# Shared expert units on 64-row halves of the array, with a third plane of inputs copied on chip

**Trace summary.** How to read it: one execution, slowest core, us unless ns; L and a number is a source line. 1 busy time by engine, 2 the same in 40 slices (tenths; PEclk the granted TensorE clock), 3 DMA queues, 4 the chain that set the end, 5 groups by cost and what they waited for, 6 DMA issues and landing times.

```text
span 765.1 us, 17114 instructions
## 1 busy us (share of the span) xinstructions
PE 731.7 (96%) x6954; PEld 521.1 (68%) x6954; DVE 300.7 (39%) x804; ACT 239.2 (31%) x515; POOL 213.8 (28%) x284
## 2 busy tenths in 40 slices
PE   8999898999998899899999999999999999999996
PEld 7447565666676666657646664588889789888554
DVE  1346566566546726545232662211212211211234
ACT  0213343455546464553333201112122221122110
POOL 5536114653223221310010045211111111111263
PEclk9999999999999999999999999999999999999998
DMA  8600001800000000000000017189999999995132
GB/s 315 253 0 2 3 1 70 283 3 2 2 1 3 2 2 2 3 2 2 1 0 1 1 49 292 47 353 366 355 372 344 363 357 356 337 361 195 32 88 82
DMA packets 33485, 101.38 MB, mean 133 GB/s; under 512 B 4873, under 2 KB 19726, under 8 KB 28048
## 3 DMA queue, kind: packets, MB, share of 16 engines
q1 hardware_dynamic: 23472, 68.92, 24.9%
q0 software_dynamic: 9952, 31.60, 11.0%
HBM read 90.66 MB, written 9.83 MB: 131 GB/s over the span
## 4 chain that ended last, share of the span: by engine, by line
PE 85%; DVE 9%; issue 2%; ACT 1%; DMA 1%; POOL 0%; SPq 0%; DVEq 0%; ACTq 0%
PE PS L1575 14%; PE PS L2349 9%; PE PS L2214 8%; PE PS L2228 6%; PE PS L2353 5%; PE PS L2216 4%; PE PS L2365 3%; PE PS L2317 2%; PE PS L1581 2%; DVE sm L1319 2%; PE PS L1587 2%; PE PS L2370 2%; PE PS L1657 1%; PE PS L1999 1%; PE PS L2005 1%
## 5 line engine op out<-in xcount | busy, mean ns | idle before, releaser
L1533 DVE TENSOR_TENSOR rh<-rsg,PS 128x768 f32<-128x768 f32 x32 | 30.5, 955 | 158.4 <-ACT rsg L985 158.4
L2349 PE MATMUL PS<-xt,w_rgu 128*128 128x128 f32 x576 | 70.1, 276 | 1.0 <-ACT rsg L985 1.0
L2349 PEld LDWEIGHTS PS<-xt,w_rgu 128*128 128x128 f32 x576 | 67.5, 192 | 3.1 <-issue 3.1
L985 ACT ACTIVATE rsg<-PS 128x768 f32<-128x768 f32 x32 | 26.0, 812 | 132.5 <-PE PS L2353 101.7
L2214 PE MATMUL PS<-X,w_sgu 128*128 128x512 f32 x132 | 64.3, 609 | 0.1
L661 POOL DMA_DIRECT2D y_slots<-ys x32 | 17.6, 551 | 156.4 <-ACT ys L977 156.4
L815 ACT ACTIVATE pb<-sm,nm 128x128 f32<-128x128 f32 x144 | 42.4, 374 | 27.9 <-DVE nm L1323 27.8
L1575 PE MATMUL PS<-w_rdn,rh 128*128 128x192 f32 x288 | 50.9, 327 | 0.0
L1575 PEld LDWEIGHTS PS<-w_rdn,rh 128*128 128x128 f32 x288 | 46.2, 190 | 0.4 <-issue 0.4
L563 POOL TENSOR_TENSOR rs<-ve,minus_half 128x3 f32<-128x3 f32 x12 | 10.4, 871 | 123.8 <-DVE ve L1246 123.8
L2214 PEld LDWEIGHTS PS<-X,w_sgu 128*128 128x128 f32 x132 | 22.8, 190 | 30.9 <-issue 28.4
(11 more groups left out here) (390 smaller groups left out, 1477.6 us busy)
## 6 DMA issues: line engine op xcount, KB each, us to landing
w_rgu<-in_wgu SPq DMA_DIRECT2D x24, 1152.0 KB, 8.4
w_pgu<-in_wgu SPq DMA_DIRECT2D x16, 1152.0 KB, 7.8
w_rdn<-in_wd POOLq DMA_DIRECT2D x22, 576.0 KB, 7.1
w_pdn<-in_wd POOLq DMA_DIRECT2D x16, 576.0 KB, 6.5
x_slots<-zeros SPq DMA_DIRECT2D x1, 3072.0 KB, 20.1
xs<-x_slots SPq DMA_DIRECT2D x32, 96.0 KB, 4.7
y_slots<-ys POOLq DMA_DIRECT2D x32, 96.0 KB, 5.8
w_sgu<-in_shared_gu SPq DMA_DIRECT2D x2, 1152.0 KB
```

Source lines behind the costliest of these rows:

```text
L985: act.activation(rsg[:, j, :], PS[:, 0:2, :].rearrange("p a b -> p (a b)")[:, 0:FF], ACT.Silu).then_inc(S["r_sg"], 1)
L1533: dve.tensor_tensor(rh[:, j, :], rsg[:, j, :], PS[:, 2:4, :].rearrange("p a b -> p (a b)")[:, 0:FF], ALU.mult).then_inc(S["r_h"], 1)
L2349: pe.matmul(dst(y, m), w[:, y, 128 * m:128 * m + 128], xt[:, j, y, :], start=(m % 4 == 0), stop=False, skip_group_check=True)
```

**Timings so far.**

| | us |
|---|---|
| median of 3 runs | 767.1 (767.02, 767.1, 771.89) |
| the profiled execution, its own time | 766.63 |
| its span, first to last instruction | 765.1 |
| PE busy | 731.7 (96% of the span) |
| DVE, ACT, POOL busy | 300.7, 239.2, 213.8 |
| granted clock of PE, mean | 0.997 |

**Reference program.**

```python
x = hidden_states.reshape(-1, H)                     # 1536 tokens, H = 192
g = jnp.einsum('nh,shi->sni', x, shared_wg)          # S = 2 shared experts, I = 768
u = jnp.einsum('nh,shi->sni', x, shared_wu)
shared_out = jnp.einsum('sni,sih->snh', jax.nn.silu(g) * u, shared_wd).mean(axis=0)
...
routing_weights = jax.nn.softmax(x @ gate_w.T, axis=-1)
topk_w, topk_idx = jax.lax.top_k(routing_weights, 2)  # 16 routed experts, two per token
...
return (shared_out + routed_out).reshape(B, T, H)
```

**Patch.** Every unit now contracts 64 + 64 + 64 inputs, in three pairs of 64-row matmuls: gate always in rows 0 to 63 of the array, up always in rows 64 to 127 (function `unit`). Both `last_unit` and `up_units` call it. For that `X` gets a third plane, and SP fills it with two copies per pair of sequences, from SBUF to SBUF, after ACT has written planes 0 and 1 of that pair (`c_x3s`). The copies signal `ld_moe`, and PE waits on it where a unit first needs tokens of a further pair. The host lays the shared weights out to match. Some small tiles move in SBUF to make room (`ones`, `const_all`, `chosen`, `weight`). The number of matmul instructions of a unit goes from 4 to 6; units, banks, the wait on `e_gu` and the places of the units between other work stay.

```diff
-        X = sb("X", [128, 2, NTOK])
+        X = sb("X", [128, 3, NTOK])
...
             sp.dma_start(x_slots.rearrange("(i p) d -> p i d", p=128), ...).then_inc(S["zeroed"], 16)
+            for p in range(PAIRS):
+                at = slice(PT * p, PT * p + PT)
+                sp.wait_ge(S["c_x3s"], p + 1)
+                sp.wait_ge(ld_moe, 16 * (3 + 2 * E_S + 2 * p))
+                sp.dma_start(X[0:DR, 2, at], X[DR:128, 1, at]).then_inc(ld_moe, 16)
+                sp.dma_start(X[DR:128, 2, at], X[0:DR, 0, at]).then_inc(ld_moe, 16)
...
-                act.activation(X[:, :, PT * p:PT * p + PT], PS[:, 6:8, 0:PT], ACT.Copy).then_inc(S["c_x3s"], 1)
+                act.activation(X[:, 0:2, PT * p:PT * p + PT], PS[:, 6:8, 0:PT], ACT.Copy).then_inc(S["c_x3s"], 1)
...
+            def unit(banks, e, m, tokens):
+                for k in range(3):
+                    for c, rows in enumerate((slice(0, DR), slice(DR, 128))):
+                        mm = pe.matmul(PS[:, banks[c], :], w_sgu[rows, e, k, 128 * m:128 * m + 128], X[rows, k, tokens],
+                                       start=(k == 0), stop=(k == 2))
+                mm.then_inc(S["e_up"], 1)
+
             def last_unit(n):
-                for c in range(2):
-                    pe.matmul(PS[:, 5 + c, :], w_sgu[:, 0, c, 128 * n:128 * n + 128], X[:, c, 0:512], start=True, stop=False)
-                for c in range(2):
-                    mm = pe.matmul(PS[:, 5 + c, :], w_sgu[REST[c], 0, 2, 128 * n:128 * n + 128], X[REST[c], 1 - c, 0:512], start=False, stop=True)
-                mm.then_inc(S["e_up"], 1)
+                unit((5, 6), 0, n, slice(0, 512))
...
                         pe.wait_ge(S["so_read"], 2 * p + 2)
-                        pe.wait_ge(ld_moe, 16 * (3 + 2 * E_S))
+                        pe.wait_ge(ld_moe, 16 * (3 + 2 * E_S + 2 * 2))
                         last_unit(0)
...
-                    for c in range(2):
-                        pe.matmul(PS[:, 2 * c + n % 2, :], w_sgu[:, e, c, cols_m], x[:, c, :], start=True, stop=False)
-                    for c in range(2):
-                        mm = pe.matmul(PS[:, 2 * c + n % 2, :], w_sgu[REST[c], e, 2, cols_m], x[REST[c], 1 - c, :], start=False, stop=True)
-                    mm.then_inc(S["e_up"], 1)
+                    if e == 0 and m == 0 and s >= 1:
+                        pe.wait_ge(ld_moe, 16 * (3 + 2 * E_S + 2 * (s + 2)))
+                    unit((n % 2, 2 + n % 2), e, m, slice(512 * s, 512 * s + 512))
...
-            pe.wait_ge(ld_moe, 16 * (3 + 2 * E_S))
             up_units(3, 3)
...
+    g, u = (i["L0_ffn_shared_" + n].reshape(E_S, 3, DR, FF).transpose(0, 2, 1, 3) for n in ("wg", "wu"))
+    a["shared_gu"] = np.ascontiguousarray(np.concatenate([g, u[:, :, [1, 2, 0]]], 1))
```

More of the change, by code:

```diff
@@ L101, in build @@
         ident = sb("ident", [128, 128])
-        ones = sb("ones", [1, 512])
+        ones = sb("ones", [1, 128])
         cols = sb("cols", [128, NCOL])
@@ L132, in build @@
         const_b = sb("const_b", [128, 2])
-        const_all = sb("const_all", [128, 2, 128])
         const = sb("const", [128, D])
@@ L146, in build @@
         acc = sb("acc", [128, NT, D])
-        X = sb("X", [128, 2, NTOK])
-        chosen = sb("chosen", [128, TOPK, NT, E_R])
-        weight = sb("weight", [128, TOPK, NT])
+        X = sb("X", [128, 3, NTOK])
         earlier = sb("earlier", [128, 128])
@@ L239, in build @@
         stT = tb("stT", [128, 6])
+        const_all = tb("const_all", [128, 2, 128])
         scr.close()
@@ L313, in build @@
         yg = (h_sb, tb3("yg", [128, NT, D]))
+        chosen = tb3("chosen", [128, TOPK, NT, E_R])
+        weight = tb3("weight", [128, TOPK, NT])
         scr3.close()
@@ L2208, in up_units @@
                     e, s = CHUNKS[k]
-                    x = X[:, :, 512 * s:512 * s + 512]
                     if n >= 2:
                         pe.wait_ge(S["e_gu"], n - 1)
-                    cols_m = slice(128 * m, 128 * m + 128)
-                    for c in range(2):
-                        pe.matmul(PS[:, 2 * c + n % 2, :], w_sgu[:, e, c, cols_m], x[:, c, :], start=True, stop=False)
-                    for c in range(2):
-                        mm = pe.matmul(PS[:, 2 * c + n % 2, :], w_sgu[REST[c], e, 2, cols_m], x[REST[c], 1 - c, :], start=False, stop=True)
-                    mm.then_inc(S["e_up"], 1)
+                    if e == 0 and m == 0 and s >= 1:
+                        pe.wait_ge(ld_moe, 16 * (3 + 2 * E_S + 2 * (s + 2)))
+                    unit((n % 2, 2 + n % 2), e, m, slice(512 * s, 512 * s + 512))
             def down_tiles(k, tiles):
@@ L2496, in layout @@
     a["ids"] = np.ascontiguousarray(np.stack([i["itok_BS_0_4999"].T, i["x_txt"].T], 1))
-    for n, g, u in (("wgu", "wg", "wu"), ("shared_gu", "shared_wg", "shared_wu")):
-        g, u = i["L0_ffn_" + g], i["L0_ffn_" + u]
-        a[n] = np.ascontiguousarray(np.stack([g[:, 0:DM], u[:, DR:], np.concatenate([u[:, 0:DR], g[:, DM:]], 1)], 2))
+    g, u = i["L0_ffn_wg"], i["L0_ffn_wu"]
+    a["wgu"] = np.ascontiguousarray(np.stack([g[:, 0:DM], u[:, DR:], np.concatenate([u[:, 0:DR], g[:, DM:]], 1)], 2))
+    g, u = (i["L0_ffn_shared_" + n].reshape(E_S, 3, DR, FF).transpose(0, 2, 1, 3) for n in ("wg", "wu"))
+    a["shared_gu"] = np.ascontiguousarray(np.concatenate([g, u[:, :, [1, 2, 0]]], 1))
     for n in ("wd", "shared_wd"):
```

**Outcome.** Run time went down by 0.71%.

| | before | after |
|---|---|---|
| median of 20 runs each | 770.8 us | 763.64 us |
| lowest of 20 | 767.01 us | 761.95 us |
| the profiled execution, its span | 766.63, 765.1 us | 763.63, 762.1 us |

The ratio is 0.9929, with a 95% interval of 0.9906 to 0.9953; a later comparison (12 runs against 17) gave 0.9958 (0.9934 to 0.9982). The runs of a kernel spread over 7 to 10 us, because TensorE's clock is not granted in full in every execution (its mean was 0.984 to 0.998 in the changed kernel's twenty). Among the runs whose clock was listed, those with a mean granted clock of 0.997 or more have medians of 767.05 us (ten of before, from the later comparisons, on three chips) and 762.5 us (eight of the first twenty of after): **4.5 us less**. In the last comparison, where both kernels ran on one chip, four such runs and two give 4.2. The forecast was 6.2.

The account below looks back on a forecast made before the run. PE was taken to bound the kernel, 96% busy and almost without waits. Fewer changes between 128-row and 64-row matmuls would save 4.7 us up to the routed stage and 1.5 after, 6.2 together: 760.5 us, range 758 to 764.

Parts of the forecast that it names:

- the load rival: Inside runs of units: weight loads show in each 64-row pair pass, 0.54 us instead of 0.43; slower, 777 us; chance 0.04.
- every seam counts: Rival: no DVE product holds PE up, so all saved 128-row/64-row changes count, 8.2 us; 758.4 to 758.9; chance 0.18.
- The tokens become the wait: Rival, before the token transposes: scatters end 2 to 4 us later than assumed, PE idles; 762 to 764 us; chance 0.13.
- Loads show in every pair pass: Full name of the load rival: passes of 0.54 us against a break-even of 0.496; 777 us; chance 0.04.
- The copies' price of 0: X copies within SBUF, needed at unit 0: 16 us of cover, so no cost; coming late had chance 0.01.
- the tail's term: Units 28 to 35, after the routed stage: of 2.6 us saved some 1.5 remain after PE's wait at unit 32.
- the opening claim: From the last pair's tail to the last down product, a microsecond less on PE shortens the end equally, unless it becomes a wait.
- a fall of the clock in the pair runs: Sign that the prediction is wrong altogether: PE's clock falling in the runs of paired 64-row passes.
- within 1%: Whole kernel: measured time within about 1%, 7.7 us, of the kernel before, taken as indistinguishable from no change; chance 0.74.

Follow-up runs that it names:

- changed_again: The changed kernel itself, run again unaltered beside another kernel on the same chip; median 765.92 us of 12 runs, 0.9958 of the kernel before.
- gate_first: The changed kernel with a unit's loops exchanged: three gate products first, then three up, not in turn; one run, 777.96 us.
- lag_order: The changed kernel with fewer POOL waits between gathers, and DVE's first gathered-row sums moved behind units 30 and 31's products; median 757.97 us, 0.986 of before.

**Why the prediction was right on PE and wrong at the end.**

The forecast was 760.5 us, from a gain of 6.2; the lowest run is 761.95 and the median 763.64, inside the range of 758 to 764. That median stands beside 770.8 for the kernel before, not beside the 767.1 that the sum began from; 767.1 times the ratio is 761.7, inside the range too.

**What held.** Each term up to the routed stage, by the starts of the same instruction in the chain of both kernels:

| run of units | forecast | measured |
|---|---|---|
| 4, 5 | 0.40 | 0.38 |
| 7, 8 | 0.20 | 0.20 |
| 10, 11 | 0.40 | 0.41 |
| 13, 14 | 0.40 | 0.43 |
| 15 to 17 | 0.5 | 0.47 |
| 18 to 23 | 2.0 | 1.99 |
| 24 to 26 | 0.8 | 0.80 |

Together 4.7 us, as forecast. Unit 0, for which the sum took 0, brought 0.20 more: DVE's instructions ahead of it run 0.48 us later than before, those behind it 0.28, and the step of 0.20 is there in each of the ten traces with this order of the products. A unit alone took 2.78 in the chain, before and after, where the prediction read 2.87; by its own terms its price for a lone unit in the load rival is 3.24 + 0.20 - 2.87 = 0.57, not 0.45. Neither slip moves the sum. The waits on DVE's products at units 5, 8, 17 and 32 stood where the prediction had put them, so *every seam counts* was wrong. *The tokens become the wait* did not come true. The whole stretch ran 1.8 us later than forecast (1.6 for the clock, the rest a later start); in it the loads of the tokens were issued from 487.2 us on, and half of the four listed landed within 2.1 us:

```profile
L466 SPq DMA_DIRECT2D xs<-x_slots x4: 328/385/458, 487.2 to 497.3; - x4
...
DMA to landing us min/median/max: 1.8/2.1/10.3
```

PE turned the first at 490.6 without a wait. In changed_again, whose clock kept, PE's list of waits names no token either. *Loads show in every pair pass* fell with the 0.43 us between the loads. The sentence of the Trainium skill that stood behind that rival ("TensorE: Matmul & The Clock Gate", Part 3, "The mechanism": a load overlaps running matmuls only on other rows) is not what these rows show: in gate_first, where only one half worked, two passes behind the first were 0.43 apart too (474.24 and 474.67), with a load of 0.19 between. The opening of that section of the Trainium skill is wider than the sentence: it has loads pulled ahead into a background weight buffer too. Which buffer a load goes to no row shows. The copies' price of 0 held: PE's wait at unit 0 was 0.7 us for DVE, as before, and none for a copy.

**The step that failed** is the tail's term: "both limits fall together, and 1.5 is left". On PE, DVE and SP the 1.5 us are there (the stores end 47.2 us behind unit 27 in place of 48.7). They did not count, because the opening claim, that a microsecond less on PE is a microsecond less at the end unless it turns into a wait, stops being true once the gathers run: POOL's 24 gathers, its own waits and its drain took 51.4 us from unit 27 on, 4.2 more than the way over PE, DVE and the stores. Counted from unit 27 the span is 0.2 us shorter where the term had 1.5. 6.2 - 1.5 = 4.7 is near the 4.5 measured between the kernels' undisturbed runs, in part by chance: the 0.20 of unit 0 and the 0.2 behind unit 27 are not in it, and what takes them back is open. The profile of before had the sign: the last sum ended at about 760, the stores some 2 us later, the span at 765.1, and the prediction did not ask what filled the last 3 us. It had taken POOL's gathers in, but only as something that DVE waits for.

**The clock.** The prediction named a fall of the clock in the pair runs as what would prove it wrong. There was none in them; the fall that the profile shows is ahead of them. Such falls are in the kernel before as well: over all comparisons its mean granted clock had a median of 0.994 (47 runs), the changed kernel's 0.995 (20 runs) and 0.992 (12). Of the eleven profiles with units of 64-row products, lag_order's, changed_again's and gate_first's among them, six show one that starts at 321.6 to 322.8 us, the others one elsewhere or none. The two profiles with the old units show none there; whether the change makes that one likelier stays open.

**The chances.** 0.74 on "within 1%" rested on a bound of 1% for what a measurement can tell. Twenty runs of each kernel told the difference to a quarter of a per cent, and a gain of 0.4 to 0.7%, by either comparison, is not none. The 1% was put down without a row behind it, and the forecast itself, 0.9% less, should have been called a gain that can be measured.

**What to carry to other kernels.**

Before a saving on the busiest engine is booked at the end of the kernel, list for every engine when its last own instruction ends and what closes it; here an engine that was 28% busy set the end by 3 us, and four microseconds came from taking its waits away. A run of products in one form of the array is worth 0.20 us for each change of form that it saves, so gather them into runs, and start each run where no product of another engine is due.

**What the runs showed of the hardware.**

- **POOL's closing drain took 7.75 us** behind POOL's last work in every kernel looked at, whether its gathers had landed or not. In the changed kernel SP's took 13 ns, ACT's 477, DVE's 784 and PE's 3115, and all these ended ahead of POOL's. What POOL's waits for no row shows; every kernel here has the same 24 gathers.
- The waits between the gathers bought nothing here: with one that never stopped POOL in place of two, each gather was still issued 1.25 us after the one before, and DVE had its rows as early or earlier.
- The two 64-row halves of the array need not alternate in PE's list to work side by side: 16.91 us for six units in blocks of three products, 15.65 in strict turns.
